# Routing tables built ahead of the last dense units, with half of the one-hots on ScalarE

**Trace summary.** The page is one execution under the profiler, slowest core; times in us unless marked ns, Lnnn a source line. Parts: engine busy times, 40 slices in busy tenths (PEclk is TensorE's granted clock), DMA queues, the critical chain, the costliest instruction groups (busy, mean ns, idle before and its releaser), DMA issues.

```text
span 526.5 us, 7093 instructions
## 1 busy us (share of the span) xinstructions
PE 428.1 (81%) x2284; PEld 358.4 (68%) x2284; DVE 355.8 (68%) x616; ACT 251.7 (48%) x453; POOL 217.4 (41%) x211
## 2 busy tenths in 40 slices
PE   0799818999999999999999999546896898987800
PEld 0444418887888888887888888445795887776700
DVE  4799983647878755647887738895976566555344
ACT  1301025535545446588755629653422567776600
POOL 3399721023422340435354350003002777775443
PEclk9999955999999999999999999856999699999955
DMA  8870010299999997796998854218002579999392
GB/s 295 286 301 0 1 41 20 75 377 331 308 376 291 310 327 222 207 240 187 293 253 240 256 173 123 88 52 246 3 1 72 156 233 301 287 283 281 106 319 80
DMA packets 43884, 105.83 MB, mean 201 GB/s; under 512 B 6066, under 2 KB 13371, under 8 KB 43016
## 3 DMA queue, kind: packets, MB, share of 16 engines
q1 hardware_dynamic: 34584, 82.52, 49.0%
q0 software_dynamic: 8400, 22.67, 14.4%
q10 hardware_dynamic: 864, 0.19, 0.2%
HBM read 82.90 MB, written 22.74 MB: 201 GB/s over the span
## 4 chain that ended last, share of the span: by engine, by line
PE 47%; DVE 13%; DMA 10%; ACT 6%; issue 6%; SPq 2%; POOL 2%; DVEq 0%; ACTq 0%; POOLq 0%
PE PS L1479 23%; PE PS L1498 13%; DMA y_rows<-AREA,DST 7%; PE PS L1599 3%; PE PS L1621 2%; DVE HLO L1038 1%; DVE X L1442 1%; PE PS L1508 1%; ACT HHI L813 1%; DMA MIX<-cw_rows 1%; DVE HF L1031 1%; DMA ROWS<-y_rows 1%; POOL AREA L733 1%; PE PS L1559 1%; DVE ROWS L167 1%
## 5 line engine op out<-in xcount | busy, mean ns | idle before, releaser
L1038 DVE TENSOR_TENSOR HLO<-HF,HHI 128x512 fp32r<-128x512 f32 x62 | 66.7, 1078 | 66.2 <-ACT HHI L813 65.0
L722 POOL TENSOR_TENSOR MIX<-SGF,MIX 128x512 f32<-128x512 f32 x44 | 59.5, 1352 | 107.8 <-ACT SGF L807 79.1
L1479 PE MATMUL PS<-XHI,WHI 128*128 128x512 f32 x248 | 98.8, 399 | 1.2 <-DVE WLO L1053 1.2
L1479 PE MATMUL PS<-XLO,WHI 128*128 128x512 f32 x248 | 98.1, 396 | 0.0
L1479 PE MATMUL PS<-XHI,WLO 128*128 128x512 f32 x248 | 97.5, 393 | 0.0
L807 ACT ACTIVATE SGF<-PS 128x512 f32<-128x512 f32 x62 | 36.9, 597 | 106.6 <-PE PS L1479 106.5
L1498 PE MATMUL PS<-WHI,HHI 128*128 128x256 f32 x248 | 72.4, 292 | 3.6 <-DVE HLO L1038 3.5
L1498 PE MATMUL PS<-WLO,HHI 128*128 128x256 f32 x248 | 70.8, 285 | 0.0
L1498 PE MATMUL PS<-WHI,HLO 128*128 128x256 f32 x248 | 70.8, 285 | 0.0
L733 POOL DMA_INDIRECT AREA<-xn_rows,SRC x32 | 35.5, 1110 | 49.5 <-DVEq L1285 40.1
L1479 PEld LDWEIGHTS PS<-XHI,WHI 128*128 128x128 f32 x248 | 47.6, 192 | 9.9 <-DVE WLO L1053 1.4
(11 more groups left out here) (207 smaller groups left out, 799.0 us busy)
## 6 DMA issues: line engine op xcount, KB each, us to landing
WRAW<-in_wall SPq DMA_DIRECT2D x62, 384.0 KB, 4.8
WLO<-low_parts POOLq DMA_DIRECT2D x37, 384.0 KB, 4.9
W<-in_w SPq DMA_DIRECT2D x16, 704.0 KB, 5.8
low_parts<-WLO SPq DMA_DIRECT2D x25, 384.0 KB, 4.6
MIX<-in_w SPq DMA_DIRECT2D x8, 704.0 KB
y_rows<-ZR SPq DMA_DIRECT2D x16, 256.0 KB, 8.7
MIX<-cw_rows SPq DMA_DIRECT2D x16, 256.0 KB, 5.2
ROWS<-y_rows SPq DMA_DIRECT2D x3, 1024.0 KB, 5.8
```

Of the source, the lines that this page charges most:

```text
L722: nc.gpsimd.tensor_tensor(SGW[:, n % 2, :], SGF[:, n % 2, :], CWB[:, x % CWR, :], ALU.mult).then_inc(f_weighted, 1)
L1038: nc.vector.tensor_tensor(HLO[:, n % 3, :], HF[:, n % 2, :], HHI[:, n % 3, :].bitcast(F32), ALU.subtract).then_inc(f_hlo, 1)
L1479: last = nc.tensor.matmul(PS[:, bank, :], low(w, n)[:, col:col + P], a[:, k, half(h), :].rearrange("p b t -> p (b t)"), start=(m == 0), st ...
```

**Starting point.**

| | us |
|---|---|
| median of 3 runs (lowest to highest) | 529.97 (525.37 to 530.13) |
| profiled execution: its own time | 528.53 |
| its span in the trace | 526.5 |
| PE busy (share of the span) | 428.1 (81%) |
| DVE busy | 355.8 (68%) |
| ACT busy | 251.7 (48%) |
| POOL busy | 217.4 (41%) |

**Task.**

```python
# WKV over time, for each batch row and channel (w = -exp(time_decay), u = time_first)
ww = u + kt; q = maximum(pp, ww); e1 = exp(pp - q); e2 = exp(ww - q)
y_t = (e1 * aa + e2 * vt) / (e1 * bb + e2)
# last mixture: H = 256, E = 32 experts, K = 4 chosen, F = 176, shared F = 704, CAP = 128
probs = softmax(x @ w_router);  w_topk, sel = top_k(probs, 4)
pos = (place of the token in its expert's queue);  valid = pos < 128
buf[expert, pos] = x[token]                      # gathered rows
y = (silu(buf @ w_gate) * (buf @ w_up)) @ w_down  # per expert
out[token] += y[expert, pos] * w_topk * valid
out += sigmoid(x @ w_shared_gate) * (silu(x @ sw_gate) * (x @ sw_up) @ sw_down)
```

**Change tried.** Four things. The order around the WKV of the second half changes: the exponentials of the lower and upper gap no longer stand behind the copies of chunks 54 and 55, and `choose(0)` and `select(0)` go from the middle of that WKV to the wait for the second router. `positions` has five steps on VectorE in place of ten, and two products are made in `select`. Of the four one-hots, numbers 0 and 2 are made by ScalarE as relu(1 - (t - c)^2). All four tables are made between units 56 and 58 in place of units 58 to 61, and `tables_out` stands ahead of unit 59.

```diff
+                def powers(u):            # was the first part of factors(u)
                     act.wait_ge(c_relu, 2 * u + 2)
                     nc.scalar.activation(unit(E2B, u), unit(BELOW, u), ACT.Exp, scale=-1.0).then_inc(c_exp, 1)
                     nc.scalar.activation(unit(E1B, u), unit(E1B, u), ACT.Exp, scale=-1.0).then_inc(c_exp, 1)
+
+                def raised_power(u):      # was the second part
...
+                def one_hot_act(k):
+                    act.wait_ge(d_ck, k // 2 + 1)
+                    for i in range(NB):
+                        nc.scalar.activation(OHD[:, i, :], IOTA1[:, :], ACT.Square, bias=CK[:, k, i:i + 1],
+                                             scale=-1.0).then_inc(d_square, 1)
+                    act.wait_ge(d_square, NB * (k // 2 + 1))
+                    nc.scalar.activation(flat(OHA[:, 0, :, :]), flat(OHD[:, :, :]), ACT.Relu, bias=ONES[:, 0:1],
+                                         scale=-1.0).then_inc(d_onehot_act, 1)
...
 ScalarE, around the second WKV
-                round_chunk(54)
                 silu_step(53)
-                round_hidden(52)
                 gap_parts(2)
                 gap_parts(3)
+                nc.scalar.preload_act_table_set("natural_log_exp_and_others")
+                powers(2)
+                round_hidden(52)
+                raised(2)
+                raised_power(2)
+                powers(3)
+                raised(3)
+                raised_power(3)
+                reciprocal(2)
+                round_chunk(54)
+                softmax_powers(0)
                 round_hidden(53)
+                reciprocal(3)
                 round_chunk(55)
-                nc.scalar.preload_act_table_set("natural_log_exp_and_others")
-                softmax_powers(0)
-                raised(2)
-                factors(2)
-                raised(3)
-                factors(3)
-                reciprocal(2)
-                reciprocal(3)
                 silu_step(54)
                 silu_step(55)
...
 ScalarE, units 56 to 61
-                for n in range(56, NU):
-                    silu_step(n)
-                    if n > 56:
-                        round_hidden(n - 1)
-                    if n + 2 < NU:
-                        round_chunk(n + 2)
-                    if n == NU - 1:
-                        round_weights(0)
-                round_hidden(NU - 1)
+                silu_step(56)
+                round_chunk(58)
+                silu_step(57)
+                round_hidden(56)
+                round_chunk(59)
+                silu_step(58)
+                one_hot_act(0)
+                round_chunk(60)
+                round_hidden(57)
+                one_hot_act(2)
+                round_chunk(61)
+                round_hidden(58)
+                silu_step(59)
+                round_weights(0)
+                round_hidden(59)
+                silu_step(60)
                 round_weights(1)
+                round_hidden(60)
+                silu_step(61)
+                round_hidden(61)
...
 VectorE: select, positions, one-hots
+                    v_do(nc.vector.tensor_tensor(RS[:, t, :], RK[:, t, :], SEL[:, t, :], ALU.mult))
+                    v_do(nc.vector.scalar_tensor_tensor(VN[:, t, :], RK[:, t, :], float(NTOK),
+                                                        per_tile(VAL[:, 0, t], 4, E1), ALU.mult, ALU.add))
+                    v_sync()
...
-                    v_link(nc.vector.tensor_tensor(INC[:, :, :], INC[:, :, :], TOT[:, :, :], ALU.subtract))
+                    v_link(nc.vector.scalar_tensor_tensor(all_(INC), all_(INC), 1.0, all_(TOT),
+                                                          ALU.add, ALU.subtract))
                     v_link(nc.vector.tensor_tensor(POS[:, :, :], pw, INC[:, :, :].rearrange("p e i -> p i e"), ALU.add))
-                    v_link(nc.vector.scalar_tensor_tensor(all_(SEL), all_(POS), float(P), all_(SEL),
+                    v_link(nc.vector.scalar_tensor_tensor(all_(RK), all_(POS), float(P + 1), all_(RS),
                                                           ALU.is_lt, ALU.mult))
-                    v_do(nc.vector.scalar_tensor_tensor(all_(POS), all_(POS), 1.0, all_(SEL), ALU.add, ALU.mult))
-                    v_do(nc.vector.tensor_tensor(PR[:, :, :], PR[:, :, :], SEL[:, :, :], ALU.mult))
-                    v_link(nc.vector.tensor_scalar(VN[:, :, :], RK[:, :, :], -1.0, float(NTOK), ALU.add, ALU.mult))
-                    v_link(nc.vector.tensor_tensor(VN[:, :, :], VN[:, :, :], per_tile(VAL[:, 0, :], NB, E1), ALU.add))
-                    v_do(nc.vector.tensor_tensor(VN[:, :, :], VN[:, :, :], SEL[:, :, :], ALU.mult))
-                    v_sync()
...
-                    v_link(nc.vector.tensor_tensor(
+                    if k % 2 == 0:
+                        nc.vector.engine_nop().then_inc(d_ck, 1)
+
+                def one_hot_vec(k):
+                    nc.vector.tensor_tensor(
                         OHA[:, k % 2, :, :], IOTA1[:, :].rearrange("p (o c) -> p o c", o=1).broadcast_to([P, NB, P]),
...
 VectorE, order
-                largest(0)
-                hidden(52)
                 gaps(2)
                 gaps(3)
-                hidden_rest(52)
-                hidden(53)
+                hidden(52)
                 excess(2)
                 excess(3)
-                hidden_rest(53)
-                choose(0)
-                select(0)
+                largest(0)
+                hidden(53)
                 weights_sum(2)
                 denominator(2)
+                hidden_rest(52)
                 weights_sum(3)
                 denominator(3)
                 numerator(2)
                 numerator(3)
+                hidden_rest(53)
                 correction(2)
...
                 d_normal(1)
+                choose(0)
+                d_features_rest(1)
                 add_shared(0)
-                d_features_rest(1)
                 largest(1)
+                select(0)
                 choose(1)
+                select(1)
                 hidden(56)
-                select(1)
+                positions()
+                picks(0)
+                hidden_rest(56)
+                picks(1)
+                one_hot_vec(1)
                 hidden(57)
-                hidden_rest(56)
-                positions()
+                picks(2)
                 hidden_rest(57)
-                one_hots(0)
+                picks(3)
+                one_hot_vec(3)
                 hidden(58)
                 hidden_rest(58)
-                one_hots(1)
+                tables_out()
                 hidden(59)
+                weights_rest(0)
                 hidden_rest(59)
-                one_hots(2)
                 hidden(60)
+                weights_rest(1)
                 hidden_rest(60)
-                one_hots(3)
                 hidden(61)
                 hidden_rest(61)
-                weights_rest(0)
-                tables_out()
-                weights_rest(1)
                 add_shared(1)
...
 TensorE, order
                 gate_up(57)
                 queue_counts()
+                gate_up(58)
                 down(56)
-                gate_up(58)
+                tables(0)
+                tables(1)
+                gate_up(59)
                 down(57)
-                gate_up(59)
-                tables(0)
+                tables(2)
+                tables(3)
                 down(58)
                 gate_up(60)
-                tables(1)
                 down(59)
                 gate_up(61)
-                tables(2)
                 down(60)
-                tables(3)
                 down(61)
```

More of the change, by code:

```diff
@@ L448, in build @@
         v_summed = sem("v_summed"); p_summed = sem("p_summed")
+        d_ck = sem("d_ck"); d_square = sem("d_square"); d_onehot_act = sem("d_onehot_act")
         DT = 6
@@ L548, in build @@
             TOT = fb("TOT", [P, E1, NB]); INC = fb("INC", [P, E1, NB])
-            TMP, POS, VN = EX, GT, EQ
+            TMP, POS, VN, RS = EX, GT, EQ, CE
             CK = fb("CK", [P, K1, NB])
@@ L556, in build @@
             XGH = fb("XGH", [P, 2, KT, P], F32R); XGL = fb("XGL", [P, 2, KT, P], F32R)
+            OHD = AREA[:, 6 * UB:6 * UB + NB * P].rearrange("p (i t) -> p i t", i=NB)
             XG = AREA[:, 0:GR * C].rearrange("p (g c) -> p g c", g=GR)
@@ L838, in raised @@
                                          bias=LIFT[:, u % KT:u % KT + 1], scale=-1.0).then_inc(c_raised, 1)
-                def factors(u):
+                def powers(u):
                     act.wait_ge(c_relu, 2 * u + 2)
@@ L945, in _ @@
                     if n == 32:
+                        powers(0)
                         raised(0)
-                        factors(0)
+                        raised_power(0)
                     if n == 34:
+                        powers(1)
                         raised(1)
-                        factors(1)
+                        raised_power(1)
```

(26 more changed lines are left out.)

**Outcome.** The edit saved 1.0% of the run time.

The change took 523.84 us (median of 20 runs, 518.0 to 529.91) against 528.13 us (median of 20, 524.72 to 530.24) for the kernel before. The ratio is 0.9895, 95% interval 0.9874 to 0.9915: about 5.5 us of 528, within 4.5 to 6.7. The medians lie only 4.3 us apart, as the ratio compares fast runs alone and leaves out the change's four slowest (526.23 to 529.91 us) and none of the kernel before; the means of all runs have a ratio of 0.992. The single profiled executions lie a little further apart, 519.7 against 526.5 us of span.

A forecast was written before the change was run, and what follows sets the result against it. Bound in turn by VectorE and ScalarE in the second WKV, TensorE in the last dense units, and the wait for the first gathered rows; gains of 3 + 4 = 7 us give 523.5 us, range 519 to 529.5.

The forecast's parts named there:

- 3 + 4 = 7: Whole forecast gain: 3 us from the second WKV plus 4 us from behind the second router, giving 523.5 us.
- The WKV gives 3 us: Second half's WKV: choice and selection leave, exponentials come earlier, low parts come in, TensorE catches up two units; 3 us gain.
- The first half's selection, `select(0)`, costs about 2 us behind the second router: Behind the second router: the wait hides choose(0), but select(0) stands between softmax and choose(1), about 2 us.
- The dense units end 3 to 4 us later: Last dense units: first down product waits for positions, picks and its low part until about 381; end 3 to 4 us later.
- The first expert starts 2 us earlier than the WKV's share, and runs at full clock, 2 us more: Expert start: gather wait of 5.89 us goes, first expert starts about 2 us earlier; kept clock saves another 2 us.
- the shared sum: Ahead of the first expert: four adds, about 1.7 us, formerly hidden in the gather wait, come on the path.
- That step: First scatter: GpSimd already waited 1.25 us for the first result, so the gain passes to the end; earlier gathers bring nothing more.
- A risk that the forecast named only in passing: Units 54 and 55 caught up at half clock, WKV transposes at 353, last units gapped and 5 us later still: 535 us.

The follow-up runs named there:

- the tables' part alone: The change without its new order around the second WKV, choice and selection of the first half back in it; against the kernel before: 528.9 us, ratio 1.0013.

**Why the prediction was right, and where its sum was off.**

The forecast was 523.5 us and the measured median is 523.84. Part of that nearness is luck: the forecast started from 529.97 us, the median of three runs, and took off 6.5 us, though its own sum was 3 + 4 = 7; over 20 runs the kernel before takes 528.13 us, and the gain is 5.5 us by the ratio of 0.9895 (4.5 to 6.7) and 4.3 us by the medians. The two profiled executions differ by 6.8 us.

**Main cause.** Two things on the path became shorter, and a third got longer. First, the WKV of the second half no longer holds the choice of the first half: from the first router copy to the second (the copies of the router's results for the first and the second half of the tokens) it took 55.15 us where it was 59.02. With this order alone the kernel took 0.9942 of the time before (0.9911 to 0.9972), 3.1 us less. Second, the routing indices are ready early. GpSimd issues 11 gathers ahead of its first scatter, and they start at 392.3 us in place of 403.4; TensorE's wait of 5.89 us for the first gathered rows is gone, and with it the low clock behind it. The third, the dense units, paid 3.8 us for it. With the tables' part alone and TensorE's new waits filled by spare matmuls the kernel took 0.9956 (0.9925 to 0.9987), 2.3 us less; what the order around the WKV leaves of the 5.5 us is 2.4. At the first scatter the traces say the same: 3.1 us earlier with the order alone, 3.8 us with the filled tables' part, and 7.2 us with the whole change, counted from the first router copy.

That the early indices are needed shows when only that step is put back behind the dense units, with all the rest of the change kept: the ratio was 1.0006 (0.9963 to 1.0049), and by the middle of that interval all of the 5.5 us was gone. In its trace the first scatter came 4.4 us later after the second router copy than in the change, right behind the last of the 11 late gathers and 2.1 us after its data was ready. That scatter stands 0.2 us from where the order alone has it (54.51 and 54.30 us after the router copy), yet the time is 3.4 us longer; the traces don't show where the rest of that goes. The shorter `positions` was not run by itself, so its share of the tables' part isn't known.

**The WKV gives 3 us: right, a little low.** The stage gave 3.9 us. The forecast said that TensorE, which idles for chunk 54 and then has two units to catch up, would do part of that at a lower clock. It did; the chain of waits after the change goes through it:

```profile
335.55 0.84 ACT WHI L794
...
336.43 5.44 PE PS L1512 x12
341.87 1.44 PE PS L1531 x12
343.31 2.75 PE PS L1512 x12
346.05 1.45 PE PS L1531 x12
347.50 0.67 DVE HLO L1066
348.17 1.21 DVE X L1193 x2
```

Unit 54's gate and up took 5.44 us where unit 55's took 2.75. VectorE has its own work without a gap from 330.2 up to 348.1, so a faster TensorE would probably have gained little here; no run shows it.

**The first half's selection, `select(0)`, costs about 2 us behind the second router: right in place, high in size.** In the trace of the change the softmax's sum for the second half starts 3.66 us after the second router copy where it was 2.09, 1.6 us later. At the first scatter, with the order around the WKV alone, only 0.9 us of loss was left.

**The dense units end 3 to 4 us later: right.** From the second router copy to the last down product it took 39.32 us in place of 35.54. The new waits are seen as 1.99 us for the first low part and 1.22 us for the one-hot that ScalarE makes. Of the latter the forecast said nothing: eight squares take 2.45 us and the relu 1.15, where VectorE makes one in 1.23.

```profile
375.78 2.45 ACT L879 ACTIVATE AREA<-IOTA,CK 128x128 f32<-128x128 f32 x8 [1.94 <-DVEq L1301]
378.26 1.15 ACT L882 ACTIVATE AREA<-AREA,ONES 128x1024 f32<-128x1024 f32 x1
```

With both one-hots back on VectorE the ratio was 0.9863 (0.9808 to 0.9919), no worse, though two of its six executions took 527.00 and 528.69 us where the other four took 518.13 to 523.43.

**The first expert starts 2 us earlier than the WKV's share, and runs at full clock, 2 us more: near in sum, wrong in the reason why it passes on.** The first scatter came 50.14 us after the second router copy in place of 53.43, 3.3 us earlier (4 forecast), and with the WKV's share 7.0 us earlier in all. The first expert's products start 43.10 us after that copy in place of 44.78, 1.7 us of the 3.3, and from there to the scatter it is 7.04 us in place of 8.65, the other 1.6. The forecast's 2 us for the start do not come out of its own terms: 3 to 4 us more in the dense units and 1.7 for the shared sum against a wait of 5.89 leave 0.2 to 1.2. It was nearer than they were, because the shared sum cost less than its 1.7 us: TensorE waits 1.64 us ahead of the first products where it waited 0.57. And of the 2 us for the clock its rows held only 1.2, as 2.13 us is for six products that later take 0.97. The forecast read from GpSimd's idle 1.25 us before its first scatter that it was waiting for data, so that the gain would pass whole, and that earlier gathers brought nothing more. That step failed. In the kernel before, with TensorE kept busy by 44 spare matmuls in the wait, the first expert's products took 1.1 us in place of 2.13, and yet the first scatter came only 0.6 us sooner, right behind the last of 11 gathers, which GpSimd issues one per 1.25 us or more; the time was 0.9989 of before (0.9956 to 1.0023). The whole room was 0.95 us, since 0.30 of the idle 1.25 lie between any two issues of GpSimd; its timeline before has the first and the last of the 11 gathers:

```profile
403.43 1.51 POOL L733 DMA_INDIRECT AREA<-xn_rows,SRC  x1 [40.10 <-DVEq L1285]
...
417.18 0.95 POOL L733 DMA_INDIRECT AREA<-xn_rows,SRC  x1 [0.30 <-issue]
```

It is the earlier start of the gathers, at 392.3 in place of 403.4, that lets the faster first expert reach the end; after the change GpSimd waits 4.37 us for the first result.

**A risk that the forecast named only in passing.** With the tables' part alone, the order around the WKV being as before, the kernel took 1.0013 of the time before (0.9981 to 1.0044). Its trace has TensorE at 1.2 GHz from 382 to about 395.6 us, from 1.3 us behind a wait of 2.46 us on, and the last down product 44.84 us after the second router copy. With 15 spare matmuls in these waits the clock stayed at 2.4 GHz, that stage took 38.08 us, and the ratio was 0.9956 (0.9925 to 0.9987). The change has waits of 1.99 and 1.22 us in these places, and its trace, of one execution as each is, shows no such stretch. The same fill in the change brought nothing that can be measured (0.9886, 0.9847 to 0.9925, against 0.9895). Yet the fall is not bound to the old order: with the change's order and both one-hots on VectorE, the trace of an execution of 528.69 us has a wait of 3.04 us for the first low part, a clock that fell in it and stayed low for 13.6 us as well, and the last down product 44.78 us after the router copy. In the change's own executions the four slowest (526.23 to 529.91 us) had a mean granted clock of 0.904 to 0.921 and the five fastest (518.0 to 520.98) one of 0.928 to 0.935; where it was lost no trace shows, and why waits of 1.99 and 1.22 us did no harm in the traced one is not settled. The Trainium skill, TensorE: Matmul & The Clock Gate, section "HAM oscillation — how this bites in real kernels", tells of a kernel whose waits for DMA between bursts of matmuls throw the engine back to half rate, so that the next burst starts cold. The trace of the tables' part alone agrees in what follows, with the 32 table matmuls at 7.09 us in place of 3.79, but its waits, 2.46 and 0.99 us, are for VectorE and ScalarE, and shorter than the 3 to 5 us of that kernel.

**What to carry to other kernels.**

A step that only produces indices for a gather is worth moving ahead even when it delays the matmuls around it: here 3.8 us more in the dense units bought away 5.9 us of wait and the low clock behind it, and moved 11 gathers, some 14 us of GpSimd's issuing, off the path. Before a wait of an engine is priced at its own length, ask what the queue behind it was doing in that time: GpSimd waited only 0.95 us longer than it always does between two issues, and that was the most that anything upstream could have gained alone. And new waits of 2 to 3 us in a busy stretch of TensorE are not only their own length; where the clock falls, they can cost as much as such a move brings, and a few spare matmuls in the wait are a cheap test. A part of a change can look worthless alone for such a reason: the tables' part gave 1.0013 as it was and 0.9956 with its waits filled.

**What the runs showed of the hardware.**

With the tables' part alone TensorE's clock fell in the middle of the dense units, 1.3 us behind a wait of 2.46 us, and the low stretch lasted about 13.6 us although the engine was busy for nearly all of it. With the change's order and all one-hots on VectorE it fell 2 us into a wait of 3.04 us and again stayed low for about 13.6 us. In the change's wait of 8.91 us for chunk 54 the clock fell too, but only the first unit behind it ran low (5.44 us, the next 2.75).

An indirect DMA of 128 rows holds GpSimd for 0.94 to 1.05 us of issue as a rule, now and then for 1.5 to 1.7, with 0.30 us between two. TensorE could start on the first gathered rows 5.6 us after the start of the issue in the kernel before, and 3.0 us after it with the late indices in the changed kernel. In the first a load of 704 KB of weights was issued at 404.04 us, 0.6 us behind that gather, and the DMA share was 0.90 to 1.07 in each us from 405 to 408; in the second that load was over by about 402 us and the share was 0.21 to 0.46 there. That the load made the difference is not tested, but it means that part of the 5.89 us wait need not have been the gather's own.
